# Attention and feed-forward block: second parts by TensorE, one multiplication of each early head by GpSimd, and rearranged start and end

## What was changed

It has six parts:

- In slots 0 to 8 the remainder (`lo`) of a weight or hidden block comes from TensorE, which adds minus the rounded part onto the transposed block in PSUM, and ScalarE copies it out; VectorE's subtraction is gone there. The hidden block of step 0 is transposed between two convolutions.
- For heads 0 to 7 the third multiplication with the query (128 x 256) is GpSimd's, the other two stay with VectorE. Head 0's pair products move from GpSimd to VectorE.
- Convolutions of heads 0 to 9 write four PSUM banks in place of two.
- At the start, the loads of `x`, the first Toeplitz matrix (in two halves) and the natural weights stand in another order, part of them on ScalarE's queue; the filler matmuls of TensorE are fewer and read zeros; the statistics of step 1's query come before the loop.
- In the slots 12 and 16 the transposes of the hidden block stand behind the last up projection of the slot.
- The last down projection goes over its first half of the inner rows for all four blocks and then over the second half, in four banks, and the last two steps' results are stored block by block through SyncE's and ScalarE's queues.

```diff
+    SHARED_HEADS = TILE_STEPS * STEP_HEADS
+    m_at = [3 * g - min(g, SHARED_HEADS) for g in range(H + 1)]
...
+        def y_bank(g, j):
+            return (Y_BANK, Y_BANK + 1, D_BANK, D_BANK + 1)[j]
+        def d_bank(p, i):
+            return D_BANK + (i % 2 if p < len(PASSES) - 1 else i - blocks_to[p])
...
+        def multiply_fifth(eng, g):
+            n, k = divmod(g, STEP_HEADS)
+            y = ysb[g % 2][:, :].rearrange("p (a w) -> p a w", w=YW)
+            q = head_view(qT[n % 2], k, QW)
+            return eng.tensor_tensor(_pattern(prod[:, :], [(TERMS * HD, JB), (HD, 2), (2, DIAG)], 1),
+                                     _pattern(y, [(YW, JB), (0, 2), (1, DIAG)], HD),
+                                     _pattern(q, [(STEP_HEADS * QW, JB), (DIAG, 2), (1, DIAG)], DIAG), ALU.mult)
...
+        def closing_behind(s):
+            return closing(s) if s - LAG < GROUPS else None
+
+        def closing_ahead(s):
+            return closing(s) if s - LAG >= GROUPS else None
...
+        def seconds(s):
+            return [("w",) + gu for gu in prepared(s - 1, 2)] if s < LAG else []
+
+        def hidden_between(s):
+            return hidden_of(s) if s < LAG else None
...
@@ -296,10 +348,10 @@
         t_order = [("c", 0, bb) for bb in range(BB)]
         for s in range(SLOTS):
             late = pass_of(s - 1) is None
+            if hidden_of(s) is not None:
+                t_order += [("h", hidden_of(s), bb) for bb in range(BB)]
             if context_of(s) is not None and late:
                 t_order += [("c", context_of(s), bb) for bb in range(BB)]
-            if hidden_of(s) is not None:
-                t_order += [("h", hidden_of(s), bb) for bb in range(BB)]
...
             sp.wait_ge(kp_ready, 2)
             sp.dma_start(kpad[:, 0:KROW], kp[:, 0:KROW]).then_inc(kpad_written, 16)
+            for b in range(BLOCK_BATCHES - 1):
+                load_first_x(1, b)
             sp.wait_ge(kpad_written, 16)
-            load_toep(0)
-            for bb in range(BB):
-                for b in range(BLOCK_BATCHES):
-                    sp.dma_start(batch_of(acc_of(0, bb), b), batch_rows(x, 0, bb, b)).then_inc(x_loaded[bb], 16)
+            sp.dma_start(toep[0][:, 2 * P:L], toeplitz(0, 2 * P, 2 * P)).then_inc(toep_near, 16)
+            load_first_x(1, BLOCK_BATCHES - 1)
+            sp.dma_start(toep[0][:, 0:2 * P], toeplitz(0, 0, 2 * P)).then_inc(toep_loaded[0], 16)
             load_toep(1)
+            load_x(1)
             sp.wait_ge(kdiff_ready, 3)
             sp.dma_start(kpad[:, KROW:KALL], kp[:, KROW:KALL]).then_inc(kdiff_written, 16)
...
-                if s == 0:
-                    for i in range(WNAT):
-                        load_natural(i)
...
+                if s == 0:
+                    for i in range(WNAT):
+                        load_natural(i)
...
-                    second = n % TILE_STEPS if end[n] < len(PASSES) - 1 else 0
-                    if end[n] == p - 1 - second:
+                    second = n % TILE_STEPS
+                    if end[n] == p - 1 - second and end[n] < len(PASSES) - 1:
                         store_step(n)
                     if end[n] == p - 1 - 2 * second and n + ACC_STEPS < STEPS:
                         load_x(n + ACC_STEPS)
+
+            for n in (STEPS - 2, STEPS - 1):
+                sp.wait_ge(added, blocks_to[-1] - BB * (STEPS - 1 - n) - 1)
+                for b in range(BLOCK_BATCHES):
+                    sp.dma_start(batch_rows(out, n, 0, b), batch_of(acc_of(n, 0), b)).then_inc(stored, 16)
             sp.wait_ge(stored, ROW_INC * STEPS * BB)
...
-                                        ALU.mult).then_inc(kv_ready, 1)
+                multiply_pairs(nc.gpsimd, g)
+            def fifth_products(g):
+                if g == 0:
+                    pool.wait_ge(kpad_written, 16)
+                    pool.wait_ge(kdiff_written, 16)
+                pool.wait_ge(q_evac, (g // STEP_HEADS + 1) * BB)
+                wait(pool, reduced, g)
+                pool.wait_ge(y_evac, y_at[g + 1])
+                multiply_fifth(nc.gpsimd, g).then_inc(fifth_multiplied, 1)
 
...
-            pair_products(0)
...
+                if s < SHARED_HEADS:
+                    fifth_products(s)
...
+            def take_second(key):
+                act.wait_ge(second_ready, second_at[key] + 1)
+                bank = t_bank(*key)
+                if key[0] == "h":
+                    nc.scalar.activation(hT_of(1, *key[1:]), bank3(bank, P), ACT.Copy).then_inc(h_split, 1)
+                else:
+                    nc.scalar.activation(w_part(*key[1:], 1), ps[:, bank, :], ACT.Copy).then_inc(w_split, 1)
...
+            for b in range(BLOCK_BATCHES):
+                act.dma_start(batch_of(acc_of(0, 0), b), batch_rows(x, 0, 0, b)).then_inc(x_loaded[0], 16)
...
+                        if j == 1:
+                            for key in seconds(s):
+                                take_second(key)
+                        if j == 2 and hidden_between(s) is not None:
+                            round_h(hidden_between(s))
+                        if j == 3 and hidden_between(s) is not None:
+                            for bb in range(BB):
+                                take_second(("h", hidden_between(s), bb))
...
+            for n in (STEPS - 2, STEPS - 1):
+                act.wait_ge(added, blocks_to[-1] - BB * (STEPS - 1 - n))
+                for b in range(BLOCK_BATCHES):
+                    act.dma_start(batch_rows(out, n, 1, b), batch_of(acc_of(n, 1), b)).then_inc(stored, 16)
...
-                nc.vector.tensor_tensor(_pattern(prod[:, :], [(sp, JB), (HD, 2), (2, DIAG)], 1),
-                                        _pattern(y, [(YW, JB), (0, 2), (1, DIAG)], HD),
-                                        _pattern(q, [(sq, JB), (DIAG, 2), (1, DIAG)], DIAG),
-                                        ALU.mult).then_inc(multiplied, 1)
+                if g >= SHARED_HEADS:
+                    multiply_fifth(nc.vector, g).then_inc(multiplied, 1)
 
             def reduce(g):
                 n, k = divmod(g, STEP_HEADS)
-                dve.wait_ge(multiplied, 3 * (g + 1))
+                dve.wait_ge(multiplied, m_at[g + 1])
...
+            nc.vector.memset(oT[:, 0:P], 0.0).then_inc(nothing, 1)
...
+            dve.wait_ge(c_evac, BB)
+            multiply_pairs(nc.vector, 0)
             query_deviation(0)
             normalise_query(0)
 
+            dve.wait_ge(q_normed, BB)
+            query_deviation(1)
...
-                for e in prepared(s, 2):
-                    split_w(*e)
-                if closing(s) is not None:
-                    split_h(closing(s))
+                if s >= LAG:
+                    for e in prepared(s, 2):
+                        split_w(*e)
+                if closing_ahead(s) is not None:
+                    split_h(closing_ahead(s))
                 if p is not None:
                     multiply(p, 1)
+                if closing_behind(s) is not None:
+                    split_h(closing_behind(s))
                 if multiplied_in(s) is not None:
...
+            def second_part(key):
+                if key[0] == "h":
+                    pe.wait_ge(h_hi, key[1] * BB + key[2] + 1)
+                    first = hT_of(0, *key[1:])
+                else:
+                    pe.wait_ge(w_hi, w_at[key[1:]] + 1)
+                    first = w_part(*key[1:], 0)
+                nc.tensor.matmul(ps[:, t_bank(*key), :], minus[:, :], first, start=False, stop=True,
+                                 skip_group_check=True).then_inc(second_ready, 1)
...
             def convolve(g, j):
+                if j == 0 and g == 0:
+                    pe.wait_ge(toep_near, 16)
+                elif j == 0 or j == 2 and g == 0:
+                    pe.wait_ge(toep_loaded[g % 2], toep_count(g))
                 if j == 0:
-                    pe.wait_ge(toep_loaded[g % 2], toep_count(g))
                     pe.wait_ge(kv_ready, g + 1)
-                wait(pe, y_evac, y_at[g] + j - 1)
+                wait(pe, y_evac, y_at[g] + j + 1 - LB)
                 for d in range(j + 1):
                     src = kv[g % 2][:, (j - d) * B * PAIRS:(j - d + 1) * B * PAIRS]
-                    ins = nc.tensor.matmul(ps[:, Y_BANK + j % 2, 0:B * PAIRS],
+                    ins = nc.tensor.matmul(ps[:, y_bank(g, j), 0:B * PAIRS],
                                            toep[g % 2][:, (LB - 1 - d) * P:(LB - d) * P], src,
                                            start=d == 0, stop=d == j)
                 ins.then_inc(y_ready, 1)
...
-                    nc.tensor.transpose(ps[:, GATE_BANK, 0:P], ident[:, :], ident[:, :])
-
+                    nc.tensor.matmul(ps[:, GATE_BANK, 0:P], oT[:, 0:P], oT[:, 0:P], start=True, stop=True)
+
+            def down_last(p):
+
+                w, i = PASSES[p][0], blocks_to[p]
+                pe.wait_ge(d_loaded[w % 2], 32 * ((w - GROUPS) // 2 + 1))
```

(111 more changed lines are left out.)

6 lines of the change are left out of this document (5 added, 1 removed).

## The program it belongs to

```python
def xattn(k, v, q, ssm_kernel, D, head_dim):       # k = v = ctx, q = layernorm(x)
    kv = einsum('bhil,bhjl->bijhl', k_, v_)
    y = irfft(rfft(kv, 2 * L) * rfft(ssm_kernel, 2 * L))[..., :L]      # causal convolution
    out = y + kv * D[None, None, None, :, None]
    out = einsum('bijhl,bhil->bjhl', out, q_)
    ...
x = x + xattn(ctx, ctx, layernorm(x), ssm_kernel, D, 8)

def ffn(h, w_gate_up, w_down):
    gate, up = split(einsum('bsh,oh->bso', h, w_gate_up), 2, axis=-1)
    return einsum('bsi,hi->bsh', silu(gate) * up, w_down)
x = x + ffn(layernorm(x), w_gate_up, w_down)
```

## Where the time went without the edit

| | value |
|---|---|
| measured median | 746.96 us |
| profiled execution's own time | 747.16 us |
| its span | 745.4 us |
| TensorE matmuls busy | 722.3 us (97%) |
| VectorE busy | 409.1 us (55%) |
| ScalarE busy | 242.6 us (33%) |
| GpSimd busy | 237.3 us (32%) |
| granted TensorE clock | 1.0 |

### One profiled run, no edit

One profiled execution on the slowest core, in us unless ns is written; L12 is line 12 of the kernel. 1 busy time (PEld: TensorE's weight loads), 2 busy tenths in 40 slices (PEclk: granted clock), 3 DMA queues, 4 the chain that ended last, 5 costly groups with the idle time before them and its releaser, 6 DMA issues.

```text
span 745.4 us, 9223 instructions
## 1 busy us (share of the span) xinstructions
PE 722.3 (97%) x3342; PEld 590.0 (79%) x3342; DVE 409.1 (55%) x517; ACT 242.6 (33%) x687; POOL 237.3 (32%) x198
## 2 busy tenths in 40 slices
PE   8996999999999999999999999999999999999996
PEld 7674788878888878888888888888888888888884
DVE  3879687675675644747455564756544532222222
ACT  3555544444344332333233232332332111111110
POOL 3424243422442424442344233532441111211210
PEclk9999999999999999999999999999999999999999
DMA  4342676675756956754555555645544455455522
GB/s 148 107 128 68 204 276 224 199 262 209 247 183 208 307 206 225 231 181 135 192 193 187 205 194 156 230 137 170 194 180 169 170 198 197 173 213 219 224 76 56
DMA packets 55053, 139.43 MB, mean 187 GB/s; under 512 B 7552, under 2 KB 27008, under 8 KB 46816
## 3 DMA queue, kind: packets, MB, share of 16 engines
q1 hardware_dynamic: 50304, 113.60, 45.4%
q10 hardware_dynamic: 4704, 25.23, 8.8%
HBM read 109.25 MB, written 29.56 MB: 186 GB/s over the span
## 4 chain that ended last, share of the span: by engine, by line
PE 87%; DVE 4%; issue 3%; SPq 2%; ACT 2%; DMA 1%; POOL 1%; POOLq 0%; DVEq 0%; ACTq 0%
PE ps L960 46%; PE ps L981 22%; PE ps L911 11%; PE ps L863 5%; PE ps L899 3%; DMA toep<-kpad 1%; DVE oT L712 1%; DVE xn L741 1%; DVE prod L690 0%; DVE prod L694 0%; SPq L422 0%; SPq L359 0%; SPq L349 0%; SPq L415 0%; DVE acc L785 0%
## 5 line engine op out<-in xcount | busy, mean ns | idle before, releaser
L960 PE MATMUL ps<-hT_hi,gu_hi 128*128 128x512 f32 x512 | 213.3, 417 | 0.0
L504 POOL TENSOR_TENSOR a_lo<-a_full,a_hi 128x512 fp32r<-128x512 f32 x64 | 82.8, 1293 | 373.8 <-ACT a_hi L602 373.8
L960 PE MATMUL ps<-hT_hi,gu_lo 128*128 128x512 f32 x512 | 200.5, 392 | 0.0
L960 PE MATMUL ps<-hT_lo,gu_hi 128*128 128x512 f32 x512 | 199.8, 390 | 0.0
L785 DVE TENSOR_TENSOR acc<-ps,acc 128x512 f32<-128x512 f32 x128 | 88.0, 688 | 102.9 <-PE ps L981 102.9
L776 DVE TENSOR_TENSOR a_full<-ps,a_full 128x512 f32<-128x512 f32 x64 | 44.2, 691 | 164.3 <-PE ps L960 164.3
L960 PEld LDWEIGHTS ps<-hT_hi,gu_lo 128*128 128x128 f32 x512 | 96.1, 188 | 20.8
L960 PEld LDWEIGHTS ps<-hT_lo,gu_hi 128*128 128x128 f32 x512 | 96.3, 188 | 20.4
L960 PEld LDWEIGHTS ps<-hT_hi,gu_hi 128*128 128x128 f32 x512 | 96.2, 188 | 20.4 <-DVE hT_lo L763 0.2
L981 PE MATMUL ps<-d_hi,a_hi 128*128 128x512 f32 x256 | 105.1, 411 | 1.4 <-POOL a_lo L504 1.4
L543 ACT ACTIVATE ysb<-ps 128x256 f32<-128x256 f32 x128 | 49.8, 389 | 158.0 <-PE ps L911 126.3
(11 more groups left out here) (61 smaller groups left out, 754.6 us busy)
## 6 DMA issues: line engine op xcount, KB each, us to landing
gu_hi<-gu_parts SPq DMA_DIRECT2D x24, 1024.0 KB, 6.5
gu_lo<-gu_parts SPq DMA_DIRECT2D x24, 1024.0 KB, 8.9
d_hi<-d_parts SPq DMA_DIRECT2D x24, 512.0 KB, 3.5
d_lo<-d_parts SPq DMA_DIRECT2D x24, 512.0 KB, 4.5
wnat<-in_L_ffn_w_gate_up SPq DMA_DIRECT2D x32, 256.0 KB, 3.4
gu_parts<-gu_hi ACTq DMA_DIRECT2D x8, 1024.0 KB, 3.9
gu_parts<-gu_lo ACTq DMA_DIRECT2D x8, 1024.0 KB, 6.8
toep<-kpad SPq DMA_DIRECT2D x22, 192.0 KB, 2.9
```

Of the source, the lines that this page charges most:

```text
L504: nc.gpsimd.tensor_tensor(lo, a_full[:, c, 0:columns(p)], hi.bitcast(F32), ALU.subtract).then_inc(a_split, 1)
L960: ins = nc.tensor.matmul(ps[:, UP_BANK if up else GATE_BANK, 0:columns(p)], w_gu[w % 2][a][:, at:at + P], hT_cols(b, steps[0], 0, columns( ...
```

## Forecast, written ahead of the run

It took TensorE as full from the first pass on and VectorE as almost never stopping before it; gains of 3 + 6 + 3 us and under 1 for transposes gave 747 - 12.5 = 734.5, leaned to 735 us, range 731 to 740.

## On the chip

Change in run time: -1.8%.

| | before | after |
|---|---|---|
| measured median | 747.39 us (746.92 to 747.98, 4 runs) | 733.71 us (733.16 to 734.77, 4 runs) |
| profiled execution's own time | 747.16 us | 733.62 us |
| its span | 745.4 us | 731.8 us |
| third head's convolution starts | 25.34 us | 21.99 us |
| first pass starts | 84.26 us | 75.77 us |

The ratio is 0.9818 (95% interval 0.9801 to 0.9835): the kernel is 13.7 us faster. The kernel before has one run more here than where its 746.96 us was given. The last three lines of the table are marks read from TensorE's timelines, and they cut the 13.6 us by which the spans differ into four: 3.35 us before the third head (25.34 - 21.99), 5.14 us more before the first pass (84.26 - 75.77 - 3.35), 2.85 us from there to the last down projection (648.01 against 645.16 us), and 2.26 us behind it (13.13 against 10.87 us).

What follows compares the result with a forecast made beforehand.

Steps and rivals of the forecast that it cites:

- The place: TensorE is full from the first pass on, so gains come only before it, about 84 us, and behind the last pass.
- The start: Before the loop: x loaded earlier on two queues and an earlier first Toeplitz half bring head 0's products about 3 us sooner.
- VectorE's 5.24 us wait for x: At the kernel's start VectorE stood idle for 5.24 us until x had landed; earlier loads were to shorten this.
- Six us of VectorE's 8.9: Between first products and first pass, 8.9 us of work leaves VectorE; 6 us taken as gain, TensorE and ScalarE being busy too.
- The remainders: Before the first pass: subtractions for four weight blocks and step 0's two hidden blocks leave VectorE, 3.9 us.
- The 1.6 us of query statistics: One step's query statistics move ahead, out of VectorE's work between first products and first pass, 1.6 us.
- GpSimd has the room: Before the first pass GpSimd can take the third multiplication of eight heads, 0.42 us each, 3.4 us off VectorE.
- the other side: Fewer fillers drop TensorE's clock in heads-only slots and GpSimd slows VectorE's multiplication: some 15 us lost, about 750 us; slower 0.02.
- The transposes in the passes: Between first and last pass: a wait or so of the hidden block's transposes goes, perhaps 1 us.
- The end: Behind the last pass: 1.4 us for a covered wait plus 1.6 us for stores, 3.0 us.
- The part for GpSimd's wait: Last down projection: the 1.43 us wait for the activations' remainder is covered by the first half's matmuls, 1.4 us.
- The part for the stores: Behind the last add: sixteen stores, 0.46 us each on one queue, no longer trail; four issues left, 1.6 us.

## Afterwards

### Why the prediction was right, and which of its terms were not

**The main cause.** The kernel gained 13.7 us (747.39 to 733.71 us), and 8.5 us of it before the first feed-forward pass, which starts at 75.77 in place of 84.26 us. No single part made that. Putting one part back at a time cost: the remainders by VectorE's subtraction again 3.7 us (737.39 us), the old order of loads, with the second step's query statistics back in their place, 3.7 us (737.41 us; 2.8 to 3.0 us in its two executions with the highest mean clock), two PSUM banks for the early convolutions 2.1 us (735.78 us), and the third multiplication on VectorE again nothing (733.55 us). Behind the first pass, the transposes moved in two slots gave 2.5 us by the times (736.26 us with them put back) and 2.8 us by the trace, and the end 2.3 us by the trace; the end was not tried alone. 3.7 + 3.7 + 2.1 + 2.5 + 2.3 is 14.3 us, or about 13.5 us with the lower figure for the loads, close to the whole. That fits a path on which TensorE, VectorE and the loads took turns, so that a wait taken away from any of them moved the first pass. The fewer fillers and the move of head 0's pair products to VectorE stayed in place in every variant, so their share is not in the sum.

**The place was right.** The prediction put the gain before the first pass and behind the last, since TensorE was busy 498.56 of 500 us between. It was 499.50 us afterwards; two waits, 2.9 us in all, left the passes, and one of 0.50 us came.

**The start: 3 us forecast, 3.35 us measured at the third head.** The forecast argued from VectorE's 5.24 us wait for x. Its first products did come 3.07 us earlier (16.87 for 19.94 us). But the stronger of two chains it did not see: in the kernel before SyncE's queue issued one load after the other, 0.46 us each, until 20.56 us, and only then the third head's Toeplitz matrix, which landed at 25.30 us; GpSimd's pair products for that head were ready at 24.8 us. Both had to come earlier. With the old load order alone put back the head started at 25.33 us again.

The 3.07 us of the first products have a second cause that the forecast did not name. In the kernel before, the two normalisations of the query took 2.70 us, because GpSimd's pair products of the second head ran from 13.65 to 15.55 us beside them; in the kernel after GpSimd waits for them, and they take 1.00 us. With the old load order put back they kept the 1.00 us, and the first products still started at 18.42 us, 1.52 us earlier than before the change. Fewer fillers belong to it as well: in the kernel before 28 of them kept TensorE busy until the first convolution started at 11.85 us, while its pair products were ready at 10.25 us and its matrix before that (with the old load order put back, and the matrix issued at the same 6.22 us, the convolution started at 9.72 us); in the kernel after it started at 10.04 us, when its half of the matrix had landed. Neither was tried alone.

**Six us of VectorE's 8.9: the size was nearly right, one of its terms was nothing.** The stretch from the third head to the first pass shrank by 5.14 us. The remainders (3.9 us in the forecast) are worth 3.4 us at the first pass and 3.7 us in the time. With VectorE's subtraction put back the path ran over VectorE, and TensorE waited 3.49 us at one place for a PSUM bank that VectorE had still to read. Some 0.3 us of it is not the subtractions: there GpSimd's multiplication fell beside VectorE's at the last two of the eight heads and made them 0.48 us longer each, where in the kernel after it cost one wait of 0.63 us. The 1.6 us of query statistics were put back only together with the loads, so they have no figure of their own.

**The step that failed: "GpSimd has the room".** The forecast took 3.4 us off VectorE for the third multiplication of eight heads. GpSimd was only 32% busy, but in the trace it and VectorE did not multiply at the same time. At five of the eight heads one of VectorE's two multiplications grew by 0.48 us (1.43 for 0.95 us, once 1.70 for 1.23 us), and at the last of the eight VectorE's sum waited 0.63 us for GpSimd: 5 x 0.48 + 0.63 = 3.0 us of the 3.4 us came back at once. With the multiplication put back on VectorE the kernel took 733.55 us, no longer than with GpSimd's help. GpSimd's instruction itself took 0.68 us beside statistics and 1.7 to 2.8 us where VectorE was ahead of it. The forecast named this slowing only as a part of its case for the other side. That the total still came out is partly luck: the four banks, which the forecast did not price, gave 2.1 us, and it had taken only 6 of its 8.9 us.

The Trainium skill, "SBUF — State Buffer", section "Who interferes with whom", says that a VectorE instruction with two SBUF inputs contends with a GpSimd instruction that reads SBUF, that a `tensor_reduce` does not, and that the ports they share are an exclusive lock, so that whoever comes second stands still. The trace agrees in the first two and nearly in the third: the multiplications read two SBUF tiles and took 0.48 us longer, the sum kept its 2.29 us while GpSimd's 1.89 us pair products ran beside it, and the 1.72 us of GpSimd are 0.15 us less than its own 0.68 us and the 1.19 us that VectorE's multiplication, started 0.04 us sooner, had still to run. At the last of the eight heads GpSimd came 0.20 us ahead of VectorE's first multiplication, behind the query's normalisation, and still ended only 0.54 us after VectorE's second: it stood still through several instructions, not one.

**The transposes in the passes: "perhaps 1 us" forecast, 2.9 us of waits gone.** The mechanism was right and the size was off. The kernel before lost 2.9 us in two waits for the remainder of the down weights, because the transposes stood in TensorE's order ahead of a whole projection that was ready. The window from 150 to 200 us, busy 48.55 of 50 us, shows the first of them, and the 1.44 us missing from 500 us in the row from 200 to 700 us are the second. Behind the projection the transposes leave a wait of 0.50 us, of the next matmuls for the hidden block's remainder. That makes 2.4 us; the stretch grew shorter by 2.8 us, and the 0.4 us between them stay open. With the transposes alone put back the kernel took 736.26 us, 2.5 us more.

**The end: 3.0 us forecast, 2.3 us measured.** The part for GpSimd's wait held: 1.27 us against 1.4 us. The part for the stores was 1.0 us against 1.6 us: the forecast left four issues behind the last add, but ScalarE's queue was still issuing the block before. Four issues take 1.84 us, the two blocks on that queue are ready 1.37 us apart, and the first four began at 726.38 us, so the last four began at 728.2 us and not at 727.7 us.

**The other side.** The forecast's strongest case was that fewer fillers let the granted clock fall. It did fall, in some executions, but only briefly: in three profiled executions of variants, after TensorE had waited about 2 us for the first Toeplitz matrix until 10 us, the clock was at 0.50 (1.2 GHz) from 12 to 14 us, and such an execution took 1.3 to 1.9 us longer than the others of its kernel (738.02 against 736.15 to 736.26 us with the transposes put back, 737.14 against 735.32 to 735.89 us with two banks). The kernel before had TensorE busy for all of 8 to 10 us with fillers, and no fall in its profiled execution. That it never has one is not shown: two other executions of it took 749.09 and 749.34 us with mean clocks of 0.992 and 0.993, and their windows were not recorded. Whether the slowest of the four executions of the whole change, 734.77 us with a mean clock of 0.997, is such a one was not seen: its windows were not recorded either. GpSimd's multiplication did cost VectorE 3.0 us in all, and nothing else of that case came.

### What to carry to other kernels

A busy share says that an engine has time, not that it can use it beside its neighbour: before moving an elementwise instruction with two SBUF inputs to GpSimd, look in a trace for a GpSimd instruction that overlaps such a one of VectorE and compare its duration with one that runs alone. TensorE (with minus the rounded part, added in PSUM) and ScalarE took over a subtraction from a loaded VectorE and no such price was seen (3.7 us gained for six blocks). And follow the queue of DMA issues like an engine: at 0.46 us an issue, what stands in front of the one load that the next work needs is a cost that no busy share shows.

### What the runs showed of the hardware that was not expected

- GpSimd and VectorE did not multiply at the same time: 128x256 on GpSimd took 0.68 us beside statistics, 1.7 us behind one VectorE multiplication and 2.82 us at the head where both of VectorE's went ahead of it.
- An instruction that reads one large SBUF tile suffered too: two normalisations of 128x512 took 2.70 us where GpSimd's pair products had started 0.08 us earlier, and 1.00 us alone.
- A wait of about 2 us of TensorE that ended at 10 us was followed by a granted clock of 0.50 in some executions and by 1.00 in others of nearly the same program. It was 1.78, 1.83, 1.86 and 1.97 us long in four profiled executions with no fall (the kernel after is the one with 1.86 us), and 1.96, 2.09 and 2.11 us in three with a fall. Waits of 2.86 us (22.5 to 25.3 us) and 3.49 us (48.9 to 52.4 us) were followed by 0.50 as well.
- A load of 256 KB that was issued 1.93 us later landed only 1.22 us later (4.08 in place of 4.79 us), with the 1 MB of other loads issued just ahead of it and not just behind. Why is not shown: these took up to 3.9 us to land, so that they ran beside it in part.
